# A two-layer decoder on one core: out-projection to squares of three chunks moved into the last elements of the attentions, and unread matmuls put at TensorE's waits

## Chip, cores and metric

The kernel runs on one core of a Trainium2 chip. The metric is the device time of one execution in microseconds (us), as the median of some runs. Instruction durations come from one further execution, which was profiled.

## What is computed

`x` holds 32 sequences of 56 rows with 128 features, `ctx` holds 32 contexts of 1500 rows. Six blocks follow each other, each on a layer-normed `x` and added to `x`:

```
x = x + linear_attention(layernorm(x))       # 16 heads of 8, elu+1 kernel, out-projection
x = x + cross_attention0(layernorm(x), ctx)  # 16 heads, softmax over 1500 keys, out-projection
x = x + experts(layernorm(x))                # 8 experts, top 2, softmax gate
x = x + retention(layernorm(x))              # decay 0.96875, no heads
x = x + cross_attention1(layernorm(x), ctx)
x = x + feed_forward(layernorm(x))           # 128 -> 512 -> 128, gelu
```

## The kernel before

Every engine has a program of its own, written out by hand; semaphores order them. The features lie on the 128 partitions, the 1792 rows (32 x 56) on the free axis, cut into CHUNKS = 4 chunks of CW = 448 columns.

**A norm** (TensorE lines 402 to 426, ScalarE 821 to 827, VectorE 1018 to 1026) goes chunk by chunk: TensorE multiplies `x` with a matrix of 1/128 (the mean, line 407), VectorE subtracts it (`cen`, 1021), ScalarE squares (`sq`, 825). Eight matmuls of 224 columns (line 413, two for each chunk) then sum the squares into one PSUM bank; their weights are slices of `group_mean`, a table that is nearly all zeros and lies in the tile `outs`. ScalarE takes the root of the whole variance (827, its table is loaded by a 1x1 activation at line 822, the first thing the norm does on that engine), VectorE the reciprocal (1023), TensorE spreads it over the partitions (424) and VectorE multiplies (1026). Between the last sum of squares and line 424 TensorE waits for the root and the reciprocal, except where the norm got a `meanwhile` (the wait for weights in norm 0, the first keys of a cross attention in norms 1 and 4).

**A cross attention** (TensorE 496 to 710) runs over 32 batch elements in `element_loop` (270 to 288): the steps local = -1, 0 and 1 and the steps B-2 to B+1 are peeled, those between are a loop. In step `local`, element `local` gets its scores and their maxima (TensorE 506, VectorE 1098), element `local-1` its turned scores (512), exponentials (ScalarE 855) and weighed values (527), and element `local-2` is finished (`copy_outs` 868 on ScalarE, `spread_sums` 534 on TensorE, `finish` 1113 to 1120 on VectorE, which writes `cT`). So in step B only turned scores, exponentials and weighing of the last element are left, and in step B+1 its finish. The turned scores fill the three banks of `turned_scores`, and each of the eight turned scores of an element waits for the exponential that empties them. Only after the whole loop does TensorE project the four chunks of `cT` (lines 707 to 710), VectorE adds them to `x` (1028 to 1031), and the next norm begins:

```
                pe.wait_ge(S["fin_done"], B * (layer + 1))
                for c in range(CHUNKS):
                    mm(bank(c)[:, :CW], wt["wo"][:, 0, :], cT[:, 0, cs(c)], start=True, stop=False)
                    mm(bank(c)[:, :CW], wt["wo"][:, 1, :], cT[:, 1, cs(c)], start=False, stop=True).then_inc(S["proj_ready"], 1)
```

**Other waits that the change touches.** `linear_attention` (TensorE 436 to 476) waits for GpSimd to copy the rows of the first group (`a0_xs`, 445), in the last of its eight groups for VectorE's masks (`a0_kvm`, 466), and before the projection (434) for VectorE's division (475). `experts` (712 to 752) multiplies the gate (716), waits for some thirty small VectorE steps (1187 to 1211) until `g_comb`, and transposes the result (720). At the start TensorE waits for `ones_mean` and `x` to land (804, 805).

The banks of PSUM are named by `bank(i)` (line 192): 0 to 2 and 7 are the ring of the scores, 3 to 5 the turned scores, 6 the sums.

Of the kernel before, what the change touches and what calls it, by code (L numbers as in the profile page):

```python
# [61 lines left out]
NEAR_PAIRS = 3  # L62
VROWS = UW // GROUPS
SPREAD = VROWS * GROUPS
RING_BANKS = (0, 1, 2, 7)
# [20 lines left out]
def build(nc, d):  # L86

    ctx = ExitStack()
    with ctx:
# [104 lines left out]

        group_mean = outs[:].rearrange("p r q -> p (r q)")[:, :SPREAD + UW - VROWS]

# [202 lines left out]
        def _(pe):  # L399
            mm = nc.tensor.matmul  # L400

            def norm(k, ready, meanwhile=None):

                for c in range(CHUNKS):
                    ready(c)
                    mm(bank(c)[:, :CW], w["ones_mean"][:], x[:, cs(c)], start=True, stop=True).then_inc(S["mean_ready"], 1)
# [8 lines left out]
                if meanwhile is not None:  # L416
                    meanwhile()
                pe.wait_ge(S["rstd_ready"], k + 1)
                for c in range(CHUNKS):
# [6 lines left out]
                    r.then_inc(S["wide_ready"], 1)  # L426

# [8 lines left out]
            def linear_attention():  # L436
# [15 lines left out]

                keys_values(0, 0)

                def body(i, p, last):
# [18 lines left out]
                group_loop(pe, body)  # L474
                pe.wait_ge(S["a0_nd_free"], GROUPS + 1)
# [20 lines left out]
            def cross(layer, k):  # L496
                wt = {n: w[f"c{layer}_{n}"] for n in ("wq", "wk", "wv", "wo")}
# [75 lines left out]
                def element(it, h):  # L573
                    local = 2 * it + h
                    b = B * layer + local
                    if live(local, 0):
# [15 lines left out]
                    if live(local, 0):  # L592
                        pe.wait_ge(S["max_done01"], b + 1)
                        score(0, 2, h, DOUBLES[0])
                    if live(local, -1):
# [7 lines left out]
                    if live(local, -1):  # L603
                        pe.wait_ge(S["exp_done2"], b)
                        turned_score(3, 1 - h)
                    if live(local, 0):
                        pe.wait_ge(S["max_done02"], b + 1)
                        score(1, 1, h, DOUBLES[0])
                    if live(local, 0, 1):
# [10 lines left out]
                    if live(local, -1):  # L620
                        pe.wait_ge(S["exp_done3"], b)
                        turned_score(4, 1 - h)
                    if live(local, 0, 1):
                        pe.wait_ge(S["max_done11"], b + 1)
                        project_v(1, h, 1)
                    if live(local, 0):
# [3 lines left out]
                        score(1, 2, h, DOUBLES[1])  # L630
                    if live(local, -1):
# [5 lines left out]
                    if live(local, 0):  # L637
# [6 lines left out]
                        score(2, 0, h, DOUBLES[0])  # L644
                        pe.wait_ge(S["max_done12"], b + 1)
                        score(2, 1, h, DOUBLES[1])
                    if live(local, -1):
# [4 lines left out]
                    if live(local, 0):  # L652
                        pe.wait_ge(S["max_done20"], b + 1)
                        score(1, 0, h, DOUBLES[0])
                        pe.wait_ge(S["max_done21"], b + 1)
                        score(3, 1, h, DOUBLES[1])
                    if live(local, -1):
# [47 lines left out]

                element_loop(pe, element)
                pe.wait_ge(S["fin_done"], B * (layer + 1))
                for c in range(CHUNKS):
                    mm(bank(c)[:, :CW], wt["wo"][:, 0, :], cT[:, 0, cs(c)], start=True, stop=False)
                    mm(bank(c)[:, :CW], wt["wo"][:, 1, :], cT[:, 1, cs(c)], start=False, stop=True).then_inc(S["proj_ready"], 1)  # L710

            def experts(k):
# [4 lines left out]
                r.then_inc(S["g_ready"], 1)  # L717
                pe.wait_ge(S["g_comb"], 1)
# [84 lines left out]

            pe.wait_ge(S["w_first"], 16)
            norm(0, lambda c: pe.wait_ge(S[f"x_in{c // 2}"], 16), lambda: weights(pe, "w_self0"))
# [3 lines left out]
            norm(2, x_after(X_A0))  # L809
# [5 lines left out]
            norm(5, x_after(X_A1))  # L815
# [4 lines left out]
        def _(act):  # L820
            def norm(k):
                nc.scalar.activation(early[:], w["eps"][0:1, :], ACT.Sqrt)
                for c in range(CHUNKS):
                    act.wait_ge(S["cen_ready"], CHUNKS * k + c + 1)
                    nc.scalar.activation(sq[:, cs(c)], cen[:, cs(c)], ACT.Square).then_inc(S["sq_ready"], 1)
                act.wait_ge(S["var_ready"], k + 1)
# [26 lines left out]
            def cross(layer):  # L853
# [43 lines left out]
                def element(it, h):  # L897
                    local = 2 * it + h
                    b = B * layer + local
                    if live(local, -2):  # L900
# [92 lines left out]
            cross(0)  # L993
            norm(2)
# [6 lines left out]
            cross(1)  # L1001
            norm(5)
# [5 lines left out]
        def _(dve):  # L1008
# [9 lines left out]
            def norm(k):  # L1018
                for c in range(CHUNKS):
                    dve.wait_ge(S["mean_ready"], CHUNKS * k + c + 1)  # L1020
                    V.tensor_tensor(cen[:, cs(c)], x[:, cs(c)], bank(c)[:, :CW], ALU.subtract).then_inc(S["cen_ready"], 1)
                dve.wait_ge(S["std_ready"], k + 1)
# [5 lines left out]
            def add_projection(p, bias):  # L1028
                for c in range(CHUNKS):
# [41 lines left out]
            def cross(layer, p):  # L1071
# [50 lines left out]
                def element(it, h):  # L1122
# [9 lines left out]
                    if live(local, 0):  # L1132
# [5 lines left out]
                        maxima(1, 1, h, DOUBLES[0])  # L1138
                    if live(local, -2):
# [339 lines left out]
```

## Time and profile before

| | us |
|---|---|
| median of 3 runs (1843.46 to 1851.38) | 1846.46 |
| the profiled execution | 1844.4 |
| its span, first to last instruction | 1842.5 |
| TensorE (PE) busy in it | 1707.9 |
| VectorE (DVE) busy | 1294.8 |
| ScalarE (ACT) busy | 1197.5 |
| GpSimd (POOL) busy | 871.8 |

### The profile page before, as it was taken

What the parts mean: (1) busy time and instruction counts of PE and PEld (TensorE: products, weight loads), DVE (VectorE), ACT (ScalarE), POOL (GpSimd) and SP (SyncE); (2) the same over time, 40 slices, a digit from 0 to 9 for tenths busy, and PEclk for the clock granted to TensorE, in tenths of its full rate; (3) what the DMA queues carried; (4) which work ended last, traced back from release to release, by engine and by line L of the source; (5) the groups of instructions that cost most, each with busy time, mean ns of one, the idle gap of its engine ahead of it and who ended that gap; (6) DMA issues with size and microseconds to landing.
All of it is one profiled execution on the core that took longest, in us unless ns stands there. A gap on an engine that the chain in (4) does not pass through costs nothing.

```text
span 1842.5 us, 60129 instructions
## 1 busy us (share of the span) xinstructions
PE 1707.9 (93%) x25568; PEld 1205.1 (65%) x25568; DVE 1294.8 (70%) x2281; ACT 1197.5 (65%) x1782; POOL 871.8 (47%) x369
## 2 busy tenths in 40 slices
PE   7878999999999999986899869999999999999978
PEld 5746777777777777764344636777777777777764
DVE  5677777878787787863233377778787787877852
ACT  2137777777777777771333237777777777777763
POOL 3155555566666555620000255666666555666600
PEclk9889999999999999997899979999999999999999
DMA  3055555555555555530000065555555555555510
GB/s 93 1 137 131 147 145 139 133 133 145 149 143 140 145 144 133 134 98 1 0 0 33 1 162 136 135 133 146 148 144 142 145 143 133 133 138 150 129 48 20
DMA packets 80361, 207.88 MB, mean 113 GB/s; under 512 B 17577, under 2 KB 20657, under 8 KB 80049
## 3 DMA queue, kind: packets, MB, share of 16 engines
q1 hardware_dynamic: 80304, 207.07, 44.5%
q8 instruction: 43, 0.70, 0.2%
q14 instruction: 14, 0.11, 0.0%
HBM read 54.51 MB, written 0.92 MB: 30 GB/s over the span
## 4 chain that ended last, share of the span: by engine, by line
PE 43%; POOL 38%; ACT 11%; DVE 3%; issue 3%; POOLq 0%; DMA 0%; ACTq 0%; DVEq 0%; SPq 0%; PEldq 0%
POOL kT L1307 10%; POOL kroom L1315 10%; PE sums L527 9%; POOL kroom L1311 9%; POOL kroom L1303 9%; ACT kT L842 6%; PE turned L512 6%; PE ring L506 4%; PE ring L486 4%; PE ring L480 4%; PE sums L731 3%; ACT qstack L861 2%; PE turned L743 2%; ACT pT L855 1%; DVE bankmax L1098 1%
## 5 line engine op out<-in xcount | busy, mean ns | idle before, releaser
L1098 DVE TENSOR_REDUCE bankmax<-ring 128x2 f32<-128x1000 f32 x768 | 893.8, 1196 | 247.2 <-PE ring L506 247.2
L855 ACT ACTIVATE pT<-turned 128x1344 f32<-128x1344 f32 x512 | 660.7, 1290 | 187.8 <-PE turned L512 179.3
L1303 POOL TENSOR_TENSOR kroom<-kT,w_zero 128x1500 bf16<-128x1500 f32 x64 | 171.9, 2686 | 527.8 <-ACT kT L842 527.8
L512 PEld LDWEIGHTS turned<-qstack,kstack 128*128 128x128 bf16 x6144 | 332.2, 98 | 125.8 <-issue 75.4
L512 PE MATMUL turned<-qstack,kstack 128*128 128x112 bf16 x6144 | 390.8, 214 | 18.7 <-ACT pT L855 17.9
L527 PE MATMUL sums<-pT,v 128*32 128x112 f32 x12288 | 347.1, 261 | 12.1 <-ACT qstack L861 5.6
L527 PEld LDWEIGHTS sums<-pT,v 128*32 128x32 f32 x12288 | 285.7, 110 | 88.8 <-issue 57.1
L506 PE MATMUL ring<-kstack,qstack 64*64 64x500 bf16 x3072 | 288.2, 398 | 46.0 <-DVE bankmax L1098 29.1
L861 ACT CAST qstack<-sums 2x224 bf16<-2x224 f32 (+1 forms) x512 | 171.3, 334 | 82.8 <-PE sums L519 79.7
L486 PE MATMUL ring<-w_c_wv,ctx_room 128*128 128x128 f32 x1488 | 212.1, 286 | 0.0
L1315 POOL TENSOR_TENSOR kroom<-kT,kroom 128x1500 bf16<-128x1500 f32 x64 | 194.4, 3037 | 9.2 <-POOL kroom L1311 0.5
L1307 POOL TENSOR_TENSOR kT<-kT,kroom 128x1500 f32<-128x1500 f32 x64 | 194.3, 3036 | 5.0
L480 PE MATMUL ring<-ctx_room,w_c_wk 128*128 128x500 f32 x372 | 190.1, 620 | 1.8 <-DVE pT L1080 1.1
L486 PEld LDWEIGHTS ring<-w_c_wv,ctx_room 128*128 128x128 f32 x1488 | 182.2, 193 | 13.8 <-issue 13.8
L1311 POOL TENSOR_TENSOR kroom<-kT,w_zero 128x1500 bf16<-128x1500 f32 x64 | 172.0, 2688 | 9.2 <-POOL kT L1307 0.5
L506 PEld LDWEIGHTS ring<-kstack,qstack 64*64 64x64 bf16 x3072 | 86.6, 104 | 135.5 <-issue 90.0
L842 ACT ACTIVATE kT<-ring,w_c_bk 128x500 f32<-128x500 f32 x186 | 119.6, 675 | 30.7 <-POOL kroom L1315 17.4
L1296 POOL TENSOR_TENSOR qstack<-qall,w_mask 128x896 bf16<-128x896 f32 (+1 forms) x64 | 107.5, 1680 | 13.5 <-ACT qall L895 13.5
L878 ACT COPY v<-ring 128x512 f32<-128x512 f32 x186 | 101.6, 546 | 10.1 <-PE ring L486 2.1
L1367 POOL COPY pT<-cT 128x224 f32 x8 | 3.0, 373 | 201.2 <-PEq L761 186.4
L1217 DVE TENSOR_TENSOR pT<-pT,ring 128x448 f32<-128x448 f32 x64 | 36.9, 618 | 81.8 <-PE ring L746 81.8
L480 PEld LDWEIGHTS ring<-ctx_room,w_c_wk 128*128 128x128 f32 x372 | 61.9, 193 | 45.4 <-issue 36.9
(214 smaller groups left out, 1423.3 us busy)
## 6 DMA issues: line engine op xcount, KB each, us to landing
kstack<-kroom SPq DMA_DIRECT2D x768, 187.5 KB, 3.7
ctx_room<-ctxT_dram SPq DMA_DIRECT2D x64, 750.0 KB, 5.5
qall<-cT SPq DMA_DIRECT2D x12, 336.0 KB, 6.3
kroom<-m_w_dram SPq DMA_DIRECT2D x1, 1024.0 KB
ctx_room<-m_w_dram SPq DMA_DIRECT2D x1, 1024.0 KB
x<-xT_dram SPq DMA_DIRECT2D x2, 448.0 KB, 4.2
outT_dram<-x SPq DMA_DIRECT2D x4, 224.0 KB, 1.9
kroom<-f_w_dram SPq DMA_DIRECT2D x2, 256.0 KB, 3.5
```

Of the source, the lines that this page charges most:

```text
L480: mm(to[:, :KCW], w[f"c{layer}_wk"][:], ctx_t[cp][:, j * KCW:(j + 1) * KCW], start=True, stop=True).then_inc(S[f"k_ready{j}"], 1)
L486: r = mm(to[0:KW, t * D:(t + 1) * D], ctx_t[cp][:, at:at + KW], w[f"c{layer}_wv"][:], start=True, stop=True)
L506: r = mm(ring[at:at + HR, banks.start + u, :KCW], qroom[h][rows, columns:columns + HR], kstack[rows, h, of_pair, j * KCW:(j + 1) * KCW], s ...
L512: r = mm(turned_scores[0:KW, kt // TPC, kt % TPC * UW:(kt % TPC + 1) * UW], kstack[:, h, u, AT[kt]:AT[kt] + KW], qstack[h][:, u, :, :], st ...
L527: m = mm(pv_sums[VW * c:VW * (c + 1), r, :], v[hp][:, kt, u, :], pT[:, u, kt, :], start=(kt == 0), stop=(kt == KT - 1))
L842: nc.scalar.activation(kT[:, j * KCW:(j + 1) * KCW], at[:, :KCW], ACT.Identity, bias=w[f"c{layer}_bk"][:]).then_inc(S[f"k_done{j}"], 1)
L855: nc.scalar.activation(pT[:, u].rearrange("p t q -> p (t q)").rearrange("p (j c) -> p j c", j=KC), turned_scores[0:KW, :, :TPC * UW], ACT. ...
L1098: V.tensor_reduce(bankmax[:, at:at + 2, j], ring[:, banks, :KCW], AX.X, ALU.max).then_inc(S[f"max_done{i}{j}"], 1)
L1303: G.tensor_tensor(kpart[0], kT[:], zero(KEYS), ALU.add).then_inc(S["k_part0"], 1)
L1307: G.tensor_tensor(kT[:], kT[:], kpart[0], ALU.subtract).then_inc(S["k_rest"], 1)
L1311: G.tensor_tensor(kpart[1], kT[:], zero(KEYS), ALU.add).then_inc(S["k_part1"], 1)
L1315: G.tensor_tensor(kpart[2], kT[:], kpart[1], ALU.subtract).then_inc(S["k_part2"], 1)
```

## The change

Two things. First, EARLY = 3 of the four chunks (their 24 elements are long finished) are projected in step B of a cross attention, between the turned scores; VectorE adds them to `x` in the same step, TensorE takes their means behind the last turned score, and in step B+1 VectorE centers them and ScalarE loads the table of the root and squares them, ahead of its last `copy_outs`. Only the fourth chunk goes the old way behind the loop, and the norm that follows starts with that chunk. Second, `keep_warm(n, bank)` issues n matmuls of 128x112 weights and 210 columns on `group_mean`, into a bank that is free; nobody reads the result. There are 5 before `x` lands, 4 in each of the norms 0, 2, 3 and 5 behind the sum of squares, 3, 3 and 6 in the linear attention, 22 behind the gate matmul, and one behind each of eight scores of step 0 in both cross attentions (`fill`).

```
+EARLY = 3
+GM = SPREAD + UW - VROWS
...
+            def mean(c):
+                mm(bank(c)[:, :CW], w["ones_mean"][:], x[:, cs(c)], start=True, stop=True).then_inc(S["mean_ready"], 1)
+            def norm(k, ready, meanwhile=None, meant=0):
-                for c in range(CHUNKS):
+                for c in range(meant, CHUNKS):
                     ready(c)
+                    mean(c)
...
                 if meanwhile is not None:
                     meanwhile()
+                else:
+                    keep_warm(4, 7)
...
+            def keep_warm(n, at):
+                for _ in range(n):
+                    mm(bank(at)[0:UW, :GM], group_mean[:, 0:UW], group_mean, start=True, stop=True)
...
+                keep_warm(3, 7)
                 keys_values(0, 0)
...
                     if not last:
                         keys_values(i + 1, 1 - p)
+                    else:
+                        keep_warm(3, 7)
                     pe.wait_ge(S["a0_kvm"], i + 1)
...
                 group_loop(pe, body)
+                keep_warm(6, 7)
                 pe.wait_ge(S["a0_nd_free"], GROUPS + 1)
...
             def cross(layer, k):
+                def fill(local):
+                    if peeled(local, 0):
+                        keep_warm(1, 6)
...
+                def project_out(c):
+                    mm(bank(c)[:, :CW], wt["wo"][:, 0, :], cT[:, 0, cs(c)], start=True, stop=False)
+                    mm(bank(c)[:, :CW], wt["wo"][:, 1, :], cT[:, 1, cs(c)], start=False, stop=True).then_inc(S["proj_ready"], 1)
+                def early_mean(c):
+                    pe.wait_ge(S["x_updated"], (X_A1 if layer else X_A0) + c + 1)
+                    mean(c)
...
                         score(0, 0, h, DOUBLES[1])
+                        fill(local)
...
                         turned_score(2, 1 - h)
+                    if peeled(local, B):
+                        pe.wait_ge(S["max_done30"], b)
+                        project_out(0)
...
                         turned_score(3, 1 - h)
+                    if peeled(local, B):
+                        pe.wait_ge(S["max_done32"], b)
+                        project_out(1)
...
                         turned_score(4, 1 - h)
+                    if peeled(local, B):
+                        project_out(2)
...
                         turned_score(7, 1 - h)
+                    if peeled(local, B):
+                        for c in range(EARLY):
+                            early_mean(c)
...
+                pe.wait_ge(S["bias_out"], layer + 1)
                 element_loop(pe, element)
                 pe.wait_ge(S["fin_done"], B * (layer + 1))
-                for c in range(CHUNKS):
...
+                project_out(EARLY)
...
                 r.then_inc(S["g_ready"], 1)
+                keep_warm(22, 1)
                 pe.wait_ge(S["g_comb"], 1)
...
+            def first_weights():
+                weights(pe, "w_self0")
+                keep_warm(4, 7)
+            pe.wait_ge(S["table_ready"], 1)
+            keep_warm(5, 7)
             pe.wait_ge(S["w_first"], 16)
...
+            norm(2, x_after(X_A0), meant=EARLY)
...
ScalarE, in element():
+                    if peeled(local, B + 1):
+                        nc.scalar.activation(early[:], w["eps"][0:1, :], ACT.Sqrt)
+                        squares(k, range(EARLY))
                     if live(local, -2):
                         act.wait_ge(S["sums_done11"], b - 1)
...
VectorE, in element():
+                    if peeled(local, B):
+                        add_early(0)
+                    if peeled(local, B + 1):
+                        center(k, range(EARLY))
                     if live(local, -2):
                         dve.wait_ge(S["den_ready"], b - 1)
                         finish(b - 2, local - 2, 3)
+                    if peeled(local, B):
+                        add_early(1)
+                        add_early(2)
...
                 element_loop(dve, element)
-                add_projection(p, bias_out)
+                add_projection(p, bias_out, range(EARLY, CHUNKS))
```

## Rows read from the trace of the kernel before

**Rows 1.** Core view: span and mean granted clock.

```profile
core 0: 1842.5 us, clock 0.969
```

**Rows 2.** Stretches: length, busy us of PE, PEld, DVE, ACT, POOL (count), PEclk, DMA.

```profile
76.00:89.70 13.70, 9.73 (x24) 6.35 (x25) 5.80 (x9) 0.00 (x0) 3.34 (x1) 0.50 0.00 0
861.10:885.00 23.90, 9.79 (x47) 6.39 (x46) 7.28 (x27) 5.71 (x11) 0.00 (x0) 0.50 0.00 1
```

**Rows 3.** Stretches, same columns: last elements of attention 0; gate.

```profile
817.30:836.90 19.60, 12.37 (x324) 10.41 (x324) 3.16 (x10) 12.81 (x17) 0.00 (x0) 1.00 0.01 3
863.10:873.00 9.90, 0.00 (x0) 0.00 (x0) 7.28 (x27) 1.59 (x2) 0.00 (x0) 0.50 0.00 0
```

**Rows 4.** Chain of waits, end of attention 0: start, us, engine, tile, line.

```profile
829.40 0.78 PE turned L512 x12
830.20 1.30 ACT pT L855
831.54 2.55 PE sums L527 x96
...
836.97 1.72 PE ring L709 x2
...
844.95 2.25 PE ring L407 x6
...
847.95 3.04 PE turned L413 x16
...
851.02 0.46 ACT pT L827
```

**Rows 5.** Groups by line and form: count, busy us, mean ns.

```profile
L825 ACT ACTIVATE pT<-pT 128x448 f32<-128x448 f32 x24 | 13.8, 577 | 48.2 <-DVE pT L1021 48.2
L1031 DVE SCALAR_TENSOR_TENSOR x<-ring,bias_out,x 128x448 f32<-128x448 f32 x6 | 4.1, 684 | 10.4 <-PE ring L710 10.4
L822 ACT ACT_TABLE_LOAD x6 | 7.7, 1283 | 0.8 <-PEq L1473 0.7
```

**Rows 6.** Chain of waits, spreading in norm 2 and in norm 5.

```profile
853.11 1.02 PE turned L424 x4
...
856.90 1.20 PE sums L424 x4
...
1811.67 1.02 PE turned L424 x4
...
1814.43 0.76 PE sums L424 x4
```

**Rows 7.** Chain of waits, norm 0.

```profile
5.10 4.82 PE ring L407 x6
...
14.40 0.46 ACT pT L827
```

**Rows 8.** Timeline of the same: ScalarE's first instruction on data.

```profile
8.10 0.20 ACT L822 ACTIVATE early<-w_eps 1x1 f32<-1x1 f32 x1 [6.07 <-DMA w_headmask<-headmask_dram]
```

**Rows 9.** Chain of waits, linear attention: first rows copied, end.

```profile
28.07 1.87 PE ring L447 x8
...
77.47 0.67 PE turned L470 x2
...
81.17 0.40 DVE pT L1061
...
83.63 4.85 PE ring L434 x6
...
89.87 2.25 PE ring L407 x6
```

**Rows 10.** Timeline: two key projections in step 0 and later.

```profile
132.94 3.70 PE L480 MATMUL ring<-ctx_room,w_c_wk 128*128 128x500 f32 x4 [0.38 <-DVE bankmax L1098]
...
159.44 1.94 PE L480 MATMUL ring<-ctx_room,w_c_wk 128*128 128x500 f32 x4
```

**Rows 11.** Chain of waits, behind the gate.

```profile
873.04 1.66 PE ring L720 x8
```

More of the change, by code:

```diff
@@ L594, in element @@
                         score(0, 2, h, DOUBLES[0])
+                        fill(local)
                     if live(local, -1):
@@ L644, in element @@
                         score(2, 0, h, DOUBLES[0])
+                        fill(local)
                         pe.wait_ge(S["max_done12"], b + 1)
                         score(2, 1, h, DOUBLES[1])
+                        fill(local)
                     if live(local, -1):
@@ L654, in element @@
                         score(1, 0, h, DOUBLES[0])
+                        fill(local)
                         pe.wait_ge(S["max_done21"], b + 1)
                         score(3, 1, h, DOUBLES[1])
+                        fill(local)
                     if live(local, -1):
@@ L802, in feed_forward @@
                     r.then_inc(S["f_y"], 1)
+            def first_weights():
[3 more added lines that the diff above has]
+            keep_warm(5, 7)
             pe.wait_ge(S["w_first"], 16)
-            norm(0, lambda c: pe.wait_ge(S[f"x_in{c // 2}"], 16), lambda: weights(pe, "w_self0"))
+            norm(0, lambda c: pe.wait_ge(S[f"x_in{c // 2}"], 16), first_weights)
             linear_attention()
@@ L814, in _ @@
             cross(1, 4)
-            norm(5, x_after(X_A1))
+            norm(5, x_after(X_A1), meant=EARLY)
             feed_forward(5)
@@ L820, in _, with squares, norm @@
         def _(act):
-            def norm(k):
-                nc.scalar.activation(early[:], w["eps"][0:1, :], ACT.Sqrt)
-                for c in range(CHUNKS):
+            def squares(k, chunks):
+                for c in chunks:
                     act.wait_ge(S["cen_ready"], CHUNKS * k + c + 1)
                     nc.scalar.activation(sq[:, cs(c)], cen[:, cs(c)], ACT.Square).then_inc(S["sq_ready"], 1)
+            def norm(k, squared=0):
+                if not squared:
+                    nc.scalar.activation(early[:], w["eps"][0:1, :], ACT.Sqrt)
+                squares(k, range(squared, CHUNKS))
                 act.wait_ge(S["var_ready"], k + 1)
@@ L992, in _ @@
             first_keys(0)
-            cross(0)
-            norm(2)
+            cross(0, 2)
+            norm(2, EARLY)
             weights(act, "w_moe")
@@ L1000, in _ @@
             first_keys(1)
-            cross(1)
-            norm(5)
+            cross(1, 5)
+            norm(5, EARLY)
             weights(act, "w_ffn")
@@ L1016, in own, with center, norm @@
                 dve.wait_ge(S["dve_step"], step[0])
-            def norm(k):
-                for c in range(CHUNKS):
+            def center(k, chunks):
+                for c in chunks:
                     dve.wait_ge(S["mean_ready"], CHUNKS * k + c + 1)
                     V.tensor_tensor(cen[:, cs(c)], x[:, cs(c)], bank(c)[:, :CW], ALU.subtract).then_inc(S["cen_ready"], 1)
+            def norm(k, centered=0):
+                center(k, range(centered, CHUNKS))
                 dve.wait_ge(S["std_ready"], k + 1)
@@ L1026, in norm, with add_projection @@
                     V.tensor_tensor(xn[:, cs(c)], cen[:, cs(c)], bank(5 + c % 2)[:, :CW], ALU.mult).then_inc(S["xn_ready"], 1)
-            def add_projection(p, bias):
-                for c in range(CHUNKS):
+            def add_projection(p, bias, chunks=range(CHUNKS)):
+                for c in chunks:
                     dve.wait_ge(S["proj_ready"], CHUNKS * p + c + 1)
@@ L1165, in element, with add_early @@
                         dve.wait_ge(S["q_first"], 16 * STACK * (layer + 1))
+                def add_early(c):
+                    dve.wait_ge(S["bias_out"], layer + 1)
+                    add_projection(p, bias_out, range(c, c + 1))
                 element_loop(dve, element)
-                dve.wait_ge(S["bias_out"], layer + 1)
-                add_projection(p, bias_out)
+                add_projection(p, bias_out, range(EARLY, CHUNKS))
             def experts():
@@ L1262, in _ @@
             norm(1)
-            cross(0, 1)
-            norm(2)
+            cross(0, 1, 2)
+            norm(2, EARLY)
             experts()
@@ L1268, in _ @@
             norm(4)
-            cross(1, 2)
-            norm(5)
+            cross(1, 2, 5)
+            norm(5, EARLY)
             feed_forward()
```

14 lines of the change are left out of this document (6 added, 8 removed).

## The prediction

> **What bounds the kernel now.** I read the core view first: the span is 1842.5 us and the mean granted clock 0.969 [rows 1]. As the clock has two levels, 1.2 and 2.4 GHz, some 6% of the span (2 x 0.031), about 114 us, ran at the lower one. The stretches show where: at the seams between the blocks, not in the long loops of the attentions. In the 13.7 us at the end of the linear attention TensorE is granted 0.50 while it is busy for 9.73 us, and behind the gate it is 0.50 for 23.9 us, busy for 9.79 [rows 2]. Ahead of each such stretch TensorE had waited for a chain of other engines. The chain of waits then shows what ends last at the seam. In the last step of attention 0 ScalarE's exponential and TensorE's turned score take turns (1.30 and 0.78 us); behind the last exponential come the weighing, the finish, and from 836.97 to 851.02 nothing but TensorE: four projections, four means, the sums of squares [rows 4]. In the 19.6 us before that TensorE is busy for 12.37 and VectorE for 3.16 only [rows 3]. So there is room for the moved work exactly where it is put, and the seams are on the path. The steady loops, which are most of the span, aren't changed.
>
> **Moved projections.** Today the seam takes 851.02 - 836.97 = 14.05 us from the first projection to ScalarE's root, and the projections are partly at the low clock: the first pair took 1.72 us [rows 4], while two 448-column instructions at full clock take 0.75 (six means in 2.25 [rows 4]). A chunk's projection is four such instructions, 1.50 us; a mean is two, 0.75. Left behind the finish are one projection 1.50, one addition 0.68 [rows 5], one mean 0.75 and the sums of squares 3.04 [rows 4]; with some 0.6 for hand-overs that is 6.6 us. The centering and square of the last chunk (a square is 0.58 [rows 5]) run while TensorE sums the six groups that are ready, 6/8 of 3.04 = 2.3 us. That saves 14.05 - 6.6 = 7.4 us.
>
> The price is paid in the step of the last element. A period of exponential and turned score is 2.15 us, of which TensorE is free for about 1.35; three projections of 1.50 are put into three of these, next to the small steps that are there already (turning of maxima, spreading of sums). If these were nothing, three times 0.15 = 0.4 us would be late; if nothing were hidden, 4.5. I take 1.0, near the first end, as the two small steps have some tenths each. The three means (2.25) go into the wait of the last weighing for the last exponential (1.30 + 0.05), so 0.9 is late. On ScalarE the table load of 1.28 and three squares of 0.58 [rows 5] stand in the queue ahead of the copy of the outputs; they run while TensorE takes means and weighs (0.9 + 2.55), about 3.0 us against 3.4, so they are hidden, narrowly: if the means come later, the copy, the spreading and the finish, all queued behind the squares, come later. On VectorE the first addition stands ahead of a finish that nobody awaits at once, and the engine is idle for most of the stretch [rows 3], so these cost nothing. No DMA moves, and GpSimd's table is still written behind the last finish, under the projection. Sum for one attention: 7.4 - 1.0 - 0.9 = 5.5. If the clock is low behind the finish, projection, mean and sums cost up to 3.9 more, so the gain lies between about 1.6 and 6.1, near the upper end, as the stretch before is at full clock now [rows 3]; I take 5.0, **10.0 for both**.
>
> The new wait for the bias ahead of the element loop costs nothing: VectorE has it while TensorE still waits for GpSimd to spread the first queries.
>
> **Unread matmuls.** The price of one: sixteen instructions of 224 columns took 3.04 us [rows 4], so 210 columns in two instructions take 0.36 at full clock and 0.72 at half (an estimate by the ratio of the levels). There are 71 of them: 26 us of work at full clock, and what counts is which of it outlasts its wait and which low stretch goes.
>
> - Norms: the wait behind the squares is 2.1 us (851.02 to 853.11 [rows 4, 6]), and four fills are 1.45, so they fit. The same spreading took 853.11 to 858.10 in norm 2, where its parts grow longer on the way, and 1811.67 to 1815.19 in norm 5 at full clock [rows 6]: 1.5 us. Norms 0, 2 and 3 had a low stretch in this execution, norm 5 had none: **4.5**, between 0 and 4.5 (at half clock four fills take 2.9 and cost 0.8 each time).
> - Start: means took 0.80 us per instruction (4.82 for six [rows 7]), twice 0.375. Five fills begin when GpSimd has written the table and end before `x` comes at 5.10, even at half clock. Means at full clock would save 3, but ScalarE waits for weights until 8.10 [rows 8] and then has four squares of 0.58, so the root moves from 14.40 [rows 7] to no earlier than 11.8: between 0 and 2.6, I take **2.0**.
> - Linear attention: three fills (1.1 at full) run while GpSimd copies the first rows, and may delay the matmuls at 28.07, which ran at half clock (1.87 for eight [rows 9]); 0, between -0.5 and +0.5. At its end the last group took 77.47 to 81.17, and the projection 83.63 to 89.87 (4.85 for six instructions, against 2.25 for the six means behind it) [rows 9], both at half clock [rows 2]. At full clock half of each is saved, 1.8 and 3.1, 4.9 in all. But if the clock has fallen before the fills, six of them take 4.3 us in a wait of 2.5, and a group of three 2.2 in a wait of 1.6: 2.4 lost. I take the middle, rather above: **2.5**.
> - Step 0 of the attentions: two key projections took 3.70, in a later step 1.94 [rows 10]. Eight fills between scores that wait for VectorE either bring the clock back before them (-1.8 and a few tenths behind them) or delay a score by some tenths. I take 1.0 each, **2.0**, between +0.6 and -4.4.
> - Gate: TensorE idles 9.90 us [rows 3], at half clock. 22 fills are 7.9 us at full clock and 15.8 at half; with a first part at half they end about when the gate does. Transposing then took 1.66 for eight of sixteen instructions at half clock [rows 11]; at full clock 1.6 is saved in all, with the small matmuls behind, **1.6**, between +6 and -2.0.
>
> The Trainium skill ("TensorE: Matmul & The Clock Gate", Part 4: PE-mode transpose) says that transposes don't bring the full clock about; by that the gate's term would be 0 and the sum 1.6 smaller. No row here shows these transposes at full clock, so I keep the term.
>
> **Sum.** 10.0 + 4.5 + 2.0 + 0 + 2.5 + 2.0 + 1.6 = 22.6 us off the profiled execution's 1844.4, 1821.8. The median of before is 2.1 above that execution, so the median after comes to about **1824**.
>
> The same page (Part 1, What's actually happening) puts the ramp of the clock at under 1% of a typical span, 18 us here, and tells that the cold count differs between runs of one kernel. Here the share at the low clock was 6% of the span [rows 1]. By the page a phase can defeat the fills in one run and not in another; that is the first rival, worked out from rows.
>
> **Rivals.**
> 1. *The fills are neutral*: the clock falls at other moments, and what is won in some waits is lost in others. Only the moved work counts: 1846.5 - 10 = 1836. For it: the low stretches begin right behind waits, and moved work shifts all of them; against: five of the terms stand at waits the fills cover almost wholly. 0.18.
> 2. *The tails take the moved work back*: each projection delays its exponential by all of its 1.50, the means by 2.25, the squares hold up the copy: 6.75 of 7.4 lost, the clock's 12.6 stay: 1833. Against it: TensorE's 7.2 idle us in that stretch [rows 3]. 0.08.
> 3. *Slower*: the clock doesn't answer to matmuls on a table of zeros, and fills run at half. The place that decides is the gate: over 0.45 us for each (9.90 / 22) it is a loss, and at 0.72 it loses 5.9. The others lose 1.6 + 1.8 + 0.6 in the linear attention and 0.8 in four norms, 13 us in all; at the same low clock the moved projections and means cost 6.75 more in each attention, which eats the 5.0: 1846.5 + 13 + 3.5 = 1863. For it: in rows 2 the clock stays low through 9.8 us of work; against: it came back while TensorE projected at the end of the linear attention [rows 9]. 0.03.
> 4. *The change does nothing that can be seen*: the waits were covered elsewhere: 1843. Against it: the seam is TensorE alone for 14 us. 0.06.
>
> **Numbers.** Forecast 0.65, rivals 0.18, 0.08, 0.03, 0.06. The bounds of the forecast itself: the best end of every term is 31 off (1815), and with half of the clock's terms and of the moved work failing about 12 (1834); the runs of before lie up to 5 us from their median, and with rivals 1 and 2 the range is 1812 to 1837. A measurement here can tell about 0.5%, 9 us, from no change: the line is 1837. Faster by more: 0.65 + 0.18 + 0.08 = 0.91, of which I move 0.02 to "same", since rival 1 lies at the line: 0.89; same 0.08; slower 0.03.
>
> **What would show it.** In the profile after: three projections between turned scores, with the exponentials late by about 1 us in all; one projection behind the finish and a seam of 6 to 7 us instead of 14; a mean clock above 0.98; line 424 without a low stretch; the gate's fills done at or just behind VectorE's last step. Exponentials pushed apart by 1.5 each, fills that run past `g_comb`, or a mean clock still at 0.97 would prove the sum wrong.

## The result and the profile after

The changed kernel takes **1823.66 us** (median of 4 runs, 1818.61 to 1826.47), the kernel before in the same session 1844.96 (4 runs, 1842.79 to 1851.38): a ratio of **0.9874, 95% interval 0.9854 to 0.9893**. The forecast was 1824. The total came out, but the gate's term had the wrong sign, and others missed to the other side.

The core view of the profiled execution (1818.61 us):

```profile
core 0: 1816.8 us, clock 0.985
```

The clock was 0.969 [rows 1]. As full speed is twice the lower one, twice what lacks to 1 is the share at 1.2 GHz: 2 x 0.015 x 1816.8 = 55 us, where it was 114. In the 59 us that are gone TensorE had worked at half speed or waited.

The chain of waits at the end of attention 0 (start, us, engine, tile, line) answers to [rows 4]:

```profile
819.96 1.30 ACT pT L913
821.30 0.77 PE turned L533 x12
822.07 2.32 PE ring L405 x6
824.39 2.48 PE sums L548 x96
826.89 0.61 ACT outs L926 x2
...
829.74 1.02 PE turned L560 x2
830.76 0.77 PE turned L561 x2
831.55 0.70 DVE x L1095
832.29 1.02 PE turned L405 x2
833.31 3.04 PE turned L418 x16
836.37 0.46 ACT pT L885
```

Behind the last finish stand one projection, one addition, one mean and the sums of squares: from 829.74 to 836.37, 6.63 us instead of 14.05. Three means (L405, 2.32) lie between the last turned score and the weighing. ScalarE copies the sums (L926) right behind the weighing, so its early squares hold nothing up.

The same view further on, spreading and gate (answers to [rows 6, 11]):

```profile
838.46 1.02 PE turned L431 x4
...
841.22 0.77 PE sums L431 x4
...
847.05 10.25 PE ring L438 x44
857.29 0.77 PE ring L768 x8
858.06 0.77 PE turned L768 x8
...
863.69 1.86 PE ring L791 x2
865.55 1.49 PE turned L791 x2
```

The last part of the spreading takes 0.77 instead of 1.20. The 22 fills (44 instructions) last 10.25 us and end as the gate does; the sixteen transposes behind them (L768) take 0.77 per eight, where eight took 1.66 [rows 11]. But the experts' first matmuls (L791) are at half speed. What TensorE waited for between the two (timeline):

```profile
863.69 1.86 PE L791 MATMUL ring<-cT,kroom 128*128 x2 [3.98 <-ACT kT L1025]
```

The view of stretches shows where the low clock went (length, busy us of PE, PEld, DVE, ACT, POOL with their counts, granted clock, DMA share, GB/s):

```profile
846.90:857.20 10.30, 10.30 (x46) 9.68 (x47) 7.29 (x27) 1.59 (x2) 0.00 (x0) 0.77 0.00 0
857.20:863.60 6.40, 2.52 (x33) 2.02 (x31) 0.00 (x0) 3.48 (x8) 0.00 (x0) 0.87 0.00 0
863.60:875.00 11.40, 11.31 (x19) 4.45 (x20) 2.30 (x4) 2.53 (x4) 0.00 (x0) 0.62 0.01 1
```

From the start of the transposes to the first pair of experts TensorE is busy for 2.52 of 6.40 us and then waits 3.98 us for ScalarE to copy the gate; behind that wait the clock is 0.62 while TensorE has 11.31 us of work. Before, the low stretch [rows 2] lay mostly over the gate's own wait, in which nobody needed the clock, and it ended in the loop's first pairs.

**Where the time went.** Each trace cut at the same instructions; a stretch lasts from the start of one to the start of the next, in us. The kernels e1 to e12 are those of the experiments. A pair is the two instructions of one of the experts' first matmuls (L791).

| stretch | before | after | e1 | e2 | e4 | e7 | e8 | e12 |
|---|---|---|---|---|---|---|---|---|
| start to norm 0's root | 14.40 | 12.87 | 13.99 | 12.87 | 12.87 | 12.86 | 12.86 | 12.87 |
| to the first query projection (spreading) | 7.01 | 5.44 | 6.97 | 5.45 | 5.44 | 5.44 | 5.44 | 5.44 |
| to the linear attention's first keys | 6.65 | 7.56 | 6.65 | 7.48 | 7.48 | 6.66 | 6.66 | 7.48 |
| to its last group's output | 49.41 | 50.94 | 50.88 | 49.72 | 51.05 | 48.33 | 48.32 | 51.07 |
| to norm 1's root | 18.47 | 13.83 | 17.50 | 13.83 | 13.83 | 13.83 | 13.84 | 13.83 |
| query projection to exponential 16, attention 0 | 83.84 | 81.01 | 82.68 | 81.79 | 82.00 | 82.67 | 81.99 | 83.12 |
| to exponential 249 | 631.97 | 631.24 | 632.54 | 631.42 | 631.42 | 631.07 | 630.82 | 631.20 |
| to norm 2's root (the seam) | 33.69 | 27.92 | 27.92 | 33.70 | 30.83 | 27.91 | 27.92 | 29.36 |
| to the gate's matmuls (spreading) | 7.87 | 6.41 | 6.41 | 6.41 | 6.41 | 6.41 | 6.41 | 6.40 |
| to the experts' loop | 23.03 | 20.90 | 22.87 | 20.68 | 21.26 | 20.10 | 21.27 | 20.90 |
| its first 16 pairs | 31.38 | 33.99 | 31.47 | 35.19 | 29.89 | 29.89 | 29.89 | 33.99 |
| norm 3's root to the retention (spreading) | 7.87 | 6.41 | 7.87 | 6.42 | 6.42 | 6.40 | 6.41 | 6.41 |
| retention, to norm 4's root | 39.93 | 38.08 | 39.93 | 36.62 | 38.20 | 39.93 | 36.59 | 38.05 |
| query projection to exponential 16, attention 1 | 82.92 | 82.03 | 82.98 | 85.10 | 81.75 | 80.58 | 84.18 | 82.37 |
| to exponential 249 | 631.50 | 631.46 | 631.47 | 631.55 | 631.47 | 632.39 | 632.50 | 631.45 |
| to norm 5's root (the seam) | 33.70 | 27.92 | 27.92 | 33.70 | 27.92 | 27.91 | 27.92 | 27.91 |

Stretches that never differ by more than 0.3 us are left out, with the one from norm 5's root through the feed-forward (30.52; 31.98 in e1).

### The profile page after: what moved, and what is told of

Its sections match the earlier page's. It is cut to its first block, busy times and chain, and to the rows that moved or that the text cites. A ratio compares the mean times of both kernels' runs of the same rounds, so it can differ in the third digit from the quotient of the medians.

```text
span 1816.8 us, 60418 instructions
## 1 busy us (share of the span) xinstructions
PE 1721.6 (95%) x25710; PEld 1220.0 (67%) x25710; DVE 1295.3 (71%) x2281; ACT 1197.0 (66%) x1782; POOL 871.8 (48%) x369
## 4 chain that ended last, share of the span: by engine, by line
PE 45%; POOL 38%; ACT 10%; DVE 3%; issue 3%; POOLq 0%; ACTq 0%; DVEq 0%
POOL kT L1381 10%; POOL kroom L1389 10%; PE sums L548 10%; POOL kroom L1385 9%; POOL kroom L1377 9%; ACT kT L900 6%; PE turned L533 6%; PE ring L527 4%; PE ring L502 4%; PE ring L496 3%; PE sums L779 3%; ACT qstack L919 2%; PE turned L791 2%; DVE bankmax L1162 1%; PE turned L418 1%
## 5 line engine op out<-in xcount | busy, mean ns | idle before, releaser
L527 PEld LDWEIGHTS ring<-kstack,qstack 64*64 64x64 bf16 x3072 | 86.4, 104 | 125.8 <-issue 80.6
L1370 POOL TENSOR_TENSOR qstack<-qall,w_mask 128x896 bf16<-128x896 f32 (+1 forms) x64 | 107.5, 1680 | 13.5 <-ACT qall L953 13.5
```

The costliest lines, as they stand in the source:

```text
L527: r = mm(ring[at:at + HR, banks.start + u, :KCW], qroom[h][rows, columns:columns + HR], kstack[rows, h, of_pair, j * KCW:(j + 1) * KCW], s ...
```

## The experiments

My theory: both parts of the change work and add up; what one low stretch costs depends on where it falls. The rival: the fills only move the low clock about, so the moved projections are all. Ratios are against the kernel before, run on the same chip; its medians there were 1846.59 (e1 to e4), 1845.86 (e5 to e8), 1846.99 (e9 to e11) and 1844.95 (e12).

**e1, the moves alone.** All unread matmuls taken out:

```
 def keep_warm(n, at):
-    for _ in range(n):
+    for _ in range(0):
```

> The moved chunks alone, with all 71 unread matmuls left out. Theory (the moved work and the clock are two gains that add up): the end of an attention, from the second exponential of the last element's last eight to the root of the norm, takes 27.9 us as in the changed kernel (33.7 before), twice 5.8 saved, so 1845 - 11.6 = 1833, between 1829 and 1838; the spreading of norms 0, 2 and 3 takes about 5.0 us again where the clock falls. Rival, fills neutral: as the changed kernel, 1824. Rival, the tails take the moved work back: 1845.

1835.78 us (7 runs, 1832.11 to 1840.71), ratio 0.993 (0.9906 to 0.9955). Both seams are 27.92, 5.78 shorter; every other stretch is within 1.5 us of before, some longer and some shorter. The moved work is worth 10.8 us by the medians, 11.6 by the seams. One of those others matters below: the spreading behind norm 2 takes 6.41 here too, without a fill.

**e2, the fills alone.** All four chunks are projected, averaged and squared behind the loop again (the calls that this leaves empty are skipped).

```
-EARLY = 3
+EARLY = 0
```

> The 71 unread matmuls alone, with all four chunks projected behind the loop as before. Theory: 1845 less 10 to 14 = 1831 to 1835; the end of an attention takes 33.7 us as before (31 to 34 with the clock there), norm 0's start to the first query projection 18.2 us instead of 21.4. Rival, fills neutral: 1845 +- 3. Rival, fills slow the kernel: over 1850.

1836.33 us (12 runs, 1826.38 to 1850.23), ratio 0.9947 (0.992 to 0.9974). The seams are those of before. The fills alone give 10.3 us by the medians, between 5 and 15 by the interval, so the rival falls. 10.8 and 10.3 make 21.1, and the whole change gave 21.3: the gains add, as closely as that interval can tell.

**e3, no fills in the gate.**

```
 r.then_inc(S["g_ready"], 1)
-keep_warm(22, 1)
 pe.wait_ge(S["g_comb"], 1)
```

> The changed kernel without the 22 matmuls behind the gate. Theory (the gate's fills only move the low stretch from the transposes into the start of the experts' loop): within 2 us of the changed kernel; the transposes to the first matmul of the loop take 8.9 us instead of 6.6, the loop's first seventeen pairs about 31.4 instead of 34.0. Rival (the fills are worth the 1.6 us of the prediction or more): 1.6 to 2.5 us slower than the changed kernel, the loop's start unchanged at 34.0.

1826.36 us (6 runs, 1821.11 to 1833.77), ratio 0.9886 (0.9854 to 0.9917). From the gate's matmuls to the loop 23.05, its first 16 pairs 31.28: 54.33 together, before 54.41, with the fills 54.89. The gate's 22 fills give nothing. The median's 2.7 us over the changed kernel can't be told apart from none.

**e4, fills behind the transposes too.**

```
 r.then_inc(S["g_combT"], 1)
+for _ in range(9):
+    mm(bank(1)[64:128, :GM], group_mean[:, 0:64], group_mean, start=True, stop=True)
 pe.wait_ge(S["g_combT_done"], 1)
```

> The changed kernel with nine more unread matmuls (128x64 weights, 210 columns, into partitions 64 to 127 of a bank that is being copied out) while ScalarE copies the transposed gate, a wait of 4 us. Theory (the low stretch at the loop's start comes from that wait): the first seventeen pairs of the loop take about 30 us instead of 34, so 3 to 4 us faster than the changed kernel. Rival (half an array's work does not hold the clock, or the transposes bring it down): 34.0 again, and the same time.

1818.96 us (6 runs, 1815.92 to 1830.31), ratio 0.9859 (0.9824 to 0.9894). The timeline behind the gate (start, us, engine, line, operation, shape):

```profile
864.12 3.41 PE L774 MATMUL ring<-outs 128*64 128x210 f32 x18
868.17 1.01 PE L793 MATMUL ring<-cT,kroom 128*128 x2 [0.64 <-ACT kT L1027]
869.02 0.92 PE L793 MATMUL turned<-cT,kroom 128*128 x2
```

and the stretch behind it:

```profile
868.00:880.00 12.00, 11.83 (x31) 5.01 (x32) 3.46 (x7) 4.74 (x8) 0.00 (x0) 1.00 0.01 1
```

The wait that let the clock fall has shrunk to 0.64 us; the first pair takes 1.01 instead of 1.86, the clock is 1.00, and the 16 pairs take 29.89 instead of 33.99. That was the theory's number. In the same execution a low stretch came behind the last finish of attention 0 (a seam of 30.83 instead of 27.92), a price that the changed kernel's trace does not have.

**e5, no fills in step 0.**

```
 if peeled(local, 0):
-    keep_warm(1, 6)
+    pass
```

> The changed kernel without the eight unread matmuls of each attention's step 0. Theory: they are what shortened step 0, by 3.6 us in the first attention and 0.9 in the second between the two traces; without them the stretch at half clock there is about 17 us long again (10.2 with them), the two key projections that took 1.9 us take 3.7, and the kernel takes about 1828 us (1826 to 1830). Rival: step 0 differs between the two traces because the low clock happens to begin at another place of the step, and eight matmuls of 0.45 us cost what they give: 1823 to 1825, the first attention's step 0 as with them.

A median of 1845.23 us over 12 runs, from 1825.78 to 1875.08; ratio 0.996 (0.9926 to 0.9993) by the nine runs up to 1850.99. Neither answer: far slower than the theory, and scattered. Its trace (1830.61 us) holds a piece of it, an idle TensorE ended by nothing that the profile shows:

```profile
152.87 0.40 PE L540 MATMUL sums<-twist,mwords 128*65 128x112 bf16 x2 [3.29 <-issue]
```

**e6, one early chunk.**

```
-EARLY = 3
+EARLY = 1
```

> The changed kernel with one chunk projected, averaged and squared within the last elements and three behind the loop. Theory: each chunk put back behind the last finish costs the same, a third of what the three gave (5.8 us an attention by the two traces, so 1.9 each): the stretch from the exponential 249 to the norm's root takes about 31.7 us instead of 27.9 in both attentions, 7.6 us in all, and the kernel about 1831 us (1829 to 1833). Rival: what the move gives is mostly the pipeline's start, one chunk's way from projection over sum, mean and subtraction to square, which one early chunk gives as well: the stretch takes about 29 us, the kernel about 1826.

1826.60 us (4 runs, 1823.6 to 1832.85), ratio 0.9895 (0.9864 to 0.9926); the seams 29.96 and 31.66. The stretches from exponential 255 to the root tell them apart (the changed kernel takes 14.27 there):

```profile
820.70:837.60 16.90, 14.12 (x139) 9.43 (x138) 5.91 (x10) 5.57 (x9) 0.35 (x3) 1.00 0.00 1
1771.60:1790.10 18.50, 15.72 (x137) 9.96 (x137) 5.92 (x10) 5.57 (x9) 0.35 (x3) 0.91 0.01 2
```

At full clock two chunks put back cost 29.96 - 27.92 = 2.04, 1.0 each and not 1.9; the second attention's 3.74 had half clock in it (0.91). The theory of equal shares falls: behind the finish the two cost 3.46 (10.09 from first projection to root, against 6.63), but one mean instead of three ahead of the weighing gives 0.87 back, and the exponentials 0.55.

**e7, three more places.** e4, and:

```
+keep_warm(6, 7)
 pe.wait_ge(S["a0_qdone"], CHUNKS)
...
-keep_warm(3, 7)
 keys_values(0, 0)
...
 element_loop(pe, element)
+for _ in range(4):
+    mm(bank(4)[:, :GM], w["ones_mean"][:], x[:, 0:GM], start=True, stop=True)
 pe.wait_ge(S["fin_done"], B * (layer + 1))
```

> The changed kernel with unread matmuls at three more places: nine behind the gate's transposes, six ahead of the wait for the linear attention's queries in place of three behind it, four ahead of each wait for an attention's last finish (these read the matrix of means and the rows of the residual, since the table is cleared there). Theory: the loop behind the gate starts at full clock (its first 17 pairs take 30 us instead of 34), the first keys are no longer 0.9 us late, and a stretch at half clock behind the last finish, which cost 2.9 us in one trace and nothing in another, comes no more: about 1818 us (1816 to 1820). Rival: the low clock only moves on to the next wait, in the linear attention and behind the norm: 1822 to 1825, the loop behind the gate again at 32 to 34 us or the retention slower by as much.

**1816.88 us** (5 runs, 1812.52 to 1817.28), ratio **0.9828** (0.9805 to 0.9852): faster than the kernel before, and than the changed kernel by as little as the two intervals part (its own begins at 0.9854). The first 16 pairs take 29.89, the first keys come 0.9 earlier than after the change, both seams are 27.91.

**e8, the retention too.** e7, and:

```
+pe.wait_ge(S["r_qk_done"], 1)
+keep_warm(5, 0)
 pe.wait_ge(S["r_qk_done"], CHUNKS)
```

> As the kernel with three more places, and five unread matmuls in the retention's wait for its copied queries and keys. Theory: the two low stretches that the kernel before showed in the retention (at 1024.9 and 1048.8 us) come and go between executions and cost 1.9 us when they come; with the wait filled they come no more, and the median lies 0 to 2 us below the kernel with three places: about 1817 us. Rival: the matmuls end behind the copies and delay the first scores: 0 to 1 us above it.

1815.62 us (6 runs, 1812.21 to 1825.48), ratio 0.9837 (0.981 to 0.9863). The retention took 36.59 instead of e7's 39.93, but e2 had 36.62 and e6 36.59 without it. By the medians no difference can be told from e7.

**e9, e5's kernel once more**, for a second trace (edit as in e5).

> The changed kernel without step 0's unread matmuls once more, for a second trace: its executions spread from 1826 to 1875 us, and the one trace of it was taken of an execution of 1831. Theory: what the slow ones lose lies in the first two steps of the attentions, where that trace showed a second low stretch behind an idle 3.3 us (two traces apart by what the stretch from the first exponential to the seventeenth shows, 44 us at full clock and 50 with it). Rival: it lies in the steady loop (631.0 to 631.9 us from exponential 16 to 249 in all traces so far, 633.3 once in the second attention), which would then take some us more.

1894.30 us, and the theory falls: the steady loop of attention 1 took 699.57 us instead of 631.5, while steps 0 and 1 were no longer than in e5. What TensorE waited for (us in total, times, longest):

```profile
PE ring L527 <- issue: 48.1, 12, 6.4
```

One of these stops in the timeline:

```profile
1155.87 0.41 PE L527 MATMUL ring<-kstack,qstack 64*64 64x500 bf16 x4
...
1162.64 0.63 PE L527 MATMUL ring<-kstack,qstack 64*64 64x500 bf16 x3 [6.37 <-issue]
1165.42 0.62 PE L527 MATMUL ring<-kstack,qstack 64*64 64x500 bf16 x1 [2.15 <-issue]
```

The stretch around it, 1155.9 to 1173.0, has TensorE busy for half the time, then at a lowered clock:

```profile
1155.90:1173.00 17.10, 8.58 (x102) 5.86 (x102) 4.57 (x12) 5.18 (x9) 0.22 (x1) 0.70 0.20 42
```

The page's DMA queues (packets, MB, share) name a suspect. In this execution:

```profile
q8 instruction: 98, 1.61, 0.4%
```

In the changed kernel's:

```profile
q8 instruction: 44, 0.72, 0.2%
```

The 54 more lie in attention 1's steady loop: there were 54 between 1155 and 1780 us, in six groups of nine, one group with each pair of stops, where the changed kernel had none from 1170 to 1700. So code that stayed through the loop there was loaded again and again here. In each of the twelve stops one or two of these packets were under way. The Trainium skill ("Runtime: NRT & Kernel Launch", Instruction fetch mechanics) says that code is fetched in blocks of 16 KiB, and that a taken branch to a block that isn't there makes the engine wait. The packets agree in size (1.61 MB / 98 = 16 KB), and the loop ends in a branch.

**e10, e7 without step 0's fills** (e7's and e5's edits together).

> The kernel with three more places, without step 0's unread matmuls. Theory: step 0's are worth several times the 2 us predicted, whatever stands elsewhere: the median lies 8 us or more above the kernel with three places (1825 or more) and the executions spread over more than 10 us, as they did in the changed kernel without them. Rival: the wide spread came from the other waits' low stretches or from that chip's executions; here the median is 1819 to 1822 and the spread under 10 us.

1821.42 us (5 runs, 1814.3 to 1823.24), ratio 0.985 (0.9826 to 0.9874). The rival's answer: no scatter. Query projection to exponential 16 took 82.03 and 82.84, against e7's 82.67 and 80.58. So it is not the want of step 0's fills by itself that scattered e5. The linear attention's loop took 56.20 here, and 48.33 in e7 with the same code there.

**e11, fills ahead of step 0.** e8, and:

```
 pe.wait_ge(S["bias_out"], layer + 1)
+keep_warm(6, 6)
 element_loop(pe, element)
...
 score(0, 0, h, DOUBLES[1])
-fill(local)
+for _ in range(4):
+    fill(local)
```

> The kernel with the retention's wait filled too, and unread matmuls in the two idle times that stand ahead of the low stretch of step 0: six in the 2.7 us before the first score, four in place of one in the 2.0 us behind it. [...] Rival: step 0 is bound by VectorE's maxima (0.93 us a score at full clock) and the chain over the casts, and the low stretch only comes later, behind the 2.8 us wait for the first exponential: 1815 to 1818, no gain.

1827.98 us (6 runs, 1814.81 to 1835.65), ratio 0.9883 (0.9856 to 0.991), by the medians 12 us above e8 (the two intervals just touch) and 15 above the 1813 that I expected. The trace is of the longest run, 1835.65. What was aimed at is there: the stretch to the first exponential takes 35.67 us instead of e8's 37.25, in attention 1 36.43 instead of 38.35. But two more stops that nothing in the profile explains (2.83 and 3.52 us) stand in attention 1's first steps, and the linear attention's loop ran mostly at half clock, 64.44 us instead of 48.32. Its stretch of fully busy TensorE:

```profile
30.50:48.00 17.50, 17.50 (x82) 16.26 (x80) 7.64 (x11) 2.42 (x4) 0.75 (x2) 0.51 0.00 0
```

**e12, e5 with small matmuls ahead of the loop.** TensorE's program gets its length back, and step 0 is left without fills:

```
 pe.wait_ge(S["bias_out"], layer + 1)
+for _ in range(8):
+    mm(bank(6)[0:UW, 0:1], group_mean[:, 0:UW], group_mean[:, 0:1], start=True, stop=True)
 element_loop(pe, element)
```

> The changed kernel without step 0's unread matmuls, but with as many matmuls of one column ahead of each attention's first step: TensorE's program is as long as in the changed kernel ahead of the attention's loop, and nothing of a length is done in step 0. The second trace without step 0's matmuls showed 98 packets of code on its queue where the changed kernel has 44, and 48 us in which TensorE stood in the attention's loop for nothing that the profile shows. Theory: how the loop's code lies in what is loaded decides how often that comes; with the same length it comes as seldom as in the changed kernel, the executions spread over 12 us or less, and the median is 1823 to 1827 (step 0's matmuls themselves worth 0 to 3 us). Rival: it comes by chance in any execution that has the low clock in step 0, wherever the code lies: a median of 1835 or more and a spread of 25 us or more, as in the kernel without them.

**1821.83 us, and six runs from 1819.85 to 1822.83**; ratio 0.9862 (0.9835 to 0.989). The scatter is gone, so e5's was no matter of the clock in step 0: there it is as low as in the kernel before (0.86 in the mean). The stretches from the query projection to exponential 16, of e12:

```profile
96.30:179.40 83.10, 68.88 (x809) 43.80 (x807) 62.14 (x105) 45.00 (x71) 50.06 (x20) 0.86 0.60 151
```

and of the changed kernel:

```profile
96.10:177.10 81.00, 69.36 (x808) 43.58 (x806) 62.40 (x105) 44.64 (x70) 50.22 (x20) 0.92 0.62 155
```

The clock is 0.86 without and 0.92 with fills; by these two traces the fills are worth 2.1 us in attention 0 and 0.3 in attention 1 (82.37 against 82.03). The other traces bear out no fixed price. Leaving out e11 and the stretches with a stop, attention 0 took 81.0 to 82.7 with these fills and 82.0 to 83.8 without; attention 1 took 80.6 to 85.1 with them and 82.4 to 84.7 without.

## Why the prediction held in total, and which step of it failed

The profiled executions differ by 1844.4 - 1818.6 = 25.8 us, the medians by 21.3; the prediction had 22.6. The execution profiled after is the fastest of its four, 5.05 us under their median, so some of what the stretches show is this execution's own.

- **Moved projections, 5.5 each taken as 5.0: right in mechanism, and in each part within 0.3 us.** The seam behind the finish shrank by 7.42 (7.4 predicted); the exponentials came 0.77 late (1.0); the means outlast their wait by 0.87 (0.9): the weighing begins 2.21 behind the start of the last exponential, where it was 1.34. The net is 5.78. The 0.5 that I took off each for a low clock behind the finish was not needed here, but such a stretch stands in attention 0 in e4 and e5 (2.9 us) and e12 (1.4), so the risk is real.
- **Norms, 4.5:** 1.46 to 1.57 in norms 0, 2 and 3, none in norm 5; 4.5 in all. Right in size. Which norms have a low stretch without fills is chance, though: in e1 norm 2 had none, and norm 5 had one (its stretch 31.98 instead of 30.52). With fills none of the four had one in any of the twelve traces.
- **Start, 2.0:** 1.53, of which e1 has 0.41 without fills.
- **Linear attention, 0 and 2.5.** Its start lost 0.91, beyond the -0.5 of my range: a step that failed, too. I had the three fills run under GpSimd's copy of the first rows, but of that copy the keys wait for 0.4 us only (e7: copy from 24.54, keys from 24.96), and the fills take 1.36:

```profile
24.55 0.68 POOL L1364 COPY pT<-cT 128x224 f32 x2 [9.70 <-PEq L453]
24.57 1.36 PE L438 MATMUL ring<-outs 128*112 128x210 f32 x6 [3.09 <-DVE pT L1104]
25.86 1.96 PE L459 MATMUL ring<-cT,pT 128*56 128x128 f32 x8
```

In e7 six fills stand ahead of the wait for the queries, which comes before that copy, and the 0.9 is back. Its end gave 18.47 - 13.83 = 4.64, nearly the upper end of 4.9: the fear that the clock falls ahead of the fills did not come true in any trace but e11's. The loop between took 1.5 longer, but so it did in e1, which has no fills.
- **Step 0, 2.0:** 2.83 and 0.89 in these two traces. Of the 3.7 in all, 2.4 belong to the fills by e12, 1.6 by e10 against e7 (-0.6 and 2.3). As the traces with and without fills overlap in attention 1 (e12), the term is neither borne out nor refuted there; the rest moves with the clock from one execution to the next.
- **Gate, 1.6: the step that failed.** The transposes came to full clock as predicted, and the stretch to the loop is 2.13 shorter; but the first 16 pairs are 2.61 longer, so the term was -0.48. "Transposing then took 1.66 for eight ... at full clock 1.6 is saved" ended the account at the transposes. I had not looked at the next wait, 4 us for ScalarE's copies, behind which the clock is down again just as the loop needs it. e3 shows the fills worth nothing; with nine more behind the transposes the 16 pairs take 4.1 less in e4, and just as much less in e7 and e8.
- **Not in the sum:** the retention gave 1.85, for it had less of the low clock this time. The granted clock in it is 0.91 before, 0.96 after, and 1.00 in e2, where it takes 36.62. In the traces it takes 36.6, some 38.2 or 39.9 us, and both ends occur without a fill in it (36.62 in e2, 39.93 in e7), so this is chance.

On the rule of the Trainium skill about transposes ("TensorE: Matmul & The Clock Gate", Part 4: PE-mode transpose): the sixteen in question took 0.77 us per eight behind unread matmuls, and 1.65 and 1.49 without these (e3). They can run at full clock when something else has raised it. Whether they would hold it can't be told from the fall behind them, as a wait lies there too. By that rule the gate's term was 0, which is nearer to the measured -0.5 than my 1.6, but for another reason.

**The rivals.** "The fills are neutral" put 1836 on the moved work alone, and e1 measures 1835.8 for just that; but the fills are worth 10.5 on top of it (21.3 less 10.8), and 10.3 alone (e2). "The tails take it back" would have needed exponentials 1.5 apart; they are 0.77 late in all. "Slower" fell with the gate's stretch: the clock did come back in it (0.77 in the mean), though the fills multiply mostly zeros. "Nothing that can be seen" fell with the ratio's interval.

The total is right partly by luck: the gate (-2.1), the late keys (-0.9), the linear attention's loop (-1.5) and the start (-0.5) were more than made up by the end of the linear attention (+2.1), step 0 (+1.7), the retention (+1.85), the seams (+1.6) and the steady loops (+0.8), some of which come and go with the execution.

## What to carry to other kernels

In this kernel unread matmuls paid in the last wait ahead of work that needs the clock (the norms, the copies behind the gate) and not in an earlier one (the gate). So follow the clock to the next wait, not to the end of the one that is filled, and put fills where the wait is longer than they are: three ahead of a wait of 0.4 us cost 0.9. Moving work from behind a barrier into idle slots ahead of it pays what the chain behind the barrier gets shorter, minus what the slots can't hide; here each further chunk paid less (1.0 us against 3.7 for the first). And when a small edit to an engine's program scatters the times of a loop that it does not touch, look at the code packets on the DMA queues before thinking of the clock.

## What the hardware showed that was not expected

- Sixteen matmuls and their weight loads fewer in each attention's first step (e5) cost 22 us in the median of all twelve runs, 14 in that of the nine shorter ones, and 68 in one loop (e9), there by stops of TensorE of 2 to 6 us during which code is loaded again. Shown: the stops, code packets under way in each of them, and that a program of the old length (e12) has runs within 3 us. Only argued: that the loop's place in the blocks of code decides, and why the same kernel does it in one execution (e9) and not in another (e5's trace has one stop). The runs without a trace fit stops better than the clock: of e5's nine shorter runs the longest lies 25.2 us above the shortest with some 30 us more at the low clock (by their spans and granted clocks), which can cost half of that at most. Single stops of 2.3 to 3.5 us, each with a code packet under way, stand in e3, e5, e9 and e11 too, in the first steps of the attentions, so the changed kernel and e7 may owe their narrow runs to a lucky length.
- e2 scatters too (1826.38 to 1850.23), but its runs fit the clock: 23.9 us with some 63 us more at the low clock, and its trace has no such stop. What starts the low state in some of its runs stays open.
- The linear attention's loop takes 48.3, 50.9, 56.2 or 64.4 us with the same instructions, as the clock falls in it or not: from 30.5 to 48.0 us TensorE was granted 0.51 in e11, busy all the time, and 0.90 in the changed kernel. What starts the low state in e10 and e11 and not in e7 and e8 stays open.
- With the fills some 48 us less ran at the low clock (e1's 2 x 0.028 x 1830.3 = 102 us against 55), and these two executions differ by 13.5 only (10.5 by the medians).
